# Graph attention pass: skip projection in feature layout, gate folded into the factors, reordered steps

**Trace summary.** The page is one execution under the profiler, slowest core; times in us unless marked ns, Lnnn a source line. Parts: engine busy times, 40 slices in busy tenths (PEclk is TensorE's granted clock), DMA queues, the critical chain, the costliest instruction groups (busy, mean ns, idle before and its releaser), DMA issues. The chain is left out here.

```text
span 8720.4 us, 140613 instructions
## 1 busy us (share of the span) xinstructions
PE 7470.5 (86%) x25143; PEld 3850.5 (44%) x25143; DVE 6325.8 (73%) x19140; ACT 4185.7 (48%) x8728; POOL 5601.6 (64%) x6217
## 2 busy tenths in 40 slices
PE   4899997999997999979999999799977789965554
PEld 1455554444443444446666566444422245532222
DVE  7444443567666888879888889788878878865555
ACT  0466665566665777744444444455523345510000
POOL 0677775877766777655444454477665556667777
PEclk8999998999998999976666666699955589965555
DMA  1588886555554555522222222277767778853332
GB/s 28 171 252 250 252 250 207 148 167 167 163 150 143 169 169 171 162 75 73 68 72 71 69 72 71 72 225 230 224 177 183 182 223 270 269 152 105 104 105 82
DMA packets 1347019, 1350.40 MB, mean 155 GB/s; under 512 B 310215, under 2 KB 958020, under 8 KB 1346764
## 3 DMA queue, kind: packets, MB, share of 16 engines
q1 hardware_dynamic: 1203420, 1110.74, 41.8%
q0 software_dynamic: 137984, 235.27, 11.4%
q10 hardware_dynamic: 5360, 1.99, 0.1%
HBM read 828.51 MB, written 528.35 MB: 156 GB/s over the span
## 5 line engine op out<-in xcount | busy, mean ns | idle before, releaser
L990 POOL DMA_INDIRECT conv_src_rows<-t_h,conv_at_src x784 | 823.2, 1050 | 261.6 <-issue 188.4
L1745 ACT ACTIVATE gcn_y<-bank 64x512 f32<-64x512 f32 (+1 forms) x392 | 232.9, 594 | 1375.2 <-PE bank L1682 1375.2
L1228 ACT ACTIVATE conv_phi<-bank,phi_b 128x512 f32<-128x512 f32 x588 | 402.7, 686 | 523.0 <-PE bank L1107 521.8
L1667 PE MATMUL bank<-ident,gcn_summed 128*128 128x128 f32 (+1 forms) x1568 | 339.6, 357 | 358.7 <-DVE gcn_summed L1787 348.8
L1106 PE MATMUL bank<-conv_srcT,w_src 128*128 128x512 f32 x1176 | 606.9, 598 | 5.2 <-ACT conv_srcT L1196 3.9
L1107 PE MATMUL bank<-conv_ownT,w_own 128*128 128x512 f32 x1176 | 603.9, 595 | 0.0
L1682 PE MATMUL bank<-gcn_degree,l_row 1*64 1x512 f32 (+1 forms) x784 | 595.6, 849 | 0.0
L1681 PE MATMUL bank<-gcn_agg,gcn_w 128*128 128x512 f32 (+2 forms) x784 | 580.9, 833 | 0.0
L1091 PE MATMUL bank<-conv_mean,psi_w 128*128 128x512 f32 x1176 | 554.9, 594 | 2.6 <-ACT conv_convT L1274 2.6
L1145 PE MATMUL bank<-conv_psi,psi_w 128*128 128x512 f32 x1176 | 553.4, 593 | 0.3 <-ACT conv_psi L1206 0.3
L1156 PE MATMUL bank<-conv_phi,phi_w 128*128 128x512 f32 x1176 | 553.5, 593 | 0.0
(11 more groups left out here) (346 smaller groups left out, 20038.6 us busy)
## 6 DMA issues: line engine op xcount, KB each, us to landing
conv_inv<-inv_count SPq DMA_DIRECT2D x294, 256.0 KB, 5.1
t_h<-conv_rows SPq DMA_DIRECT2D x196, 256.0 KB, 3.6
t_h<-conv_n_h SPq DMA_DIRECT2D x196, 256.0 KB, 3.4
gcn_mask<-same_next SPq DMA_DIRECT2D x392, 128.0 KB, 3.6
gcn_res_rows<-t_x SPq DMA_DIRECT2D x196, 256.0 KB, 2.9
conv_mask<-same_prev SPq DMA_DIRECT2D x196, 128.0 KB
conv_n_columns<-x_columns SPq DMA_DIRECT2D x98, 256.0 KB, 5.8
conv_n_rows<-x SPq DMA_DIRECT2D x98, 256.0 KB, 5.9
```

The costliest lines, as they stand in the source:

```text
L990: pool.indirect_dma_start(rows_[:, j * D:(j + 1) * D], None, table[:, :], bass.IndirectOffsetOnAxis(ap=index[:, j:j + 1], axis=0))\
```

**Timings so far.**

| what | us |
|---|---|
| median of 3 runs | 8731.94 (8731.45 to 8732.07) |
| the profiled execution's own time | 8722.15 |
| its span | 8720.4 |
| TensorE busy in the span | 7470.5 (86%) |
| VectorE busy | 6325.8 (73%) |
| ScalarE busy | 4185.7 (48%) |
| GpSimd busy | 5601.6 (64%) |
| attention pass | from about 3750 to about 5600 of the span |

**Task.**

```python
q = (feat @ Wq + bq).reshape(n, H, D)          # H = 4 heads, D = 32
k = (feat @ Wk + bk).reshape(n, H, D)
v = (feat @ Wv + bv).reshape(n, H, D)
a = jnp.einsum('ehd,ehd->eh', q[src], k[dst]) / jnp.sqrt(jnp.float32(D))
m = jax.ops.segment_max(a, dst, num_segments=n)
ex = jnp.exp(a - m[dst])
den = jax.ops.segment_sum(ex, dst, num_segments=n)
agg = jax.ops.segment_sum((ex / den[dst])[:, :, None] * v[src], dst, num_segments=n)
rst = agg.reshape(n, HD)
skip = feat @ Wskip + bskip
g = jax.nn.sigmoid(jnp.concatenate([skip, rst, skip - rst], axis=-1) @ Wgate + bgate)
rst = g * skip + (1.0 - g) * rst
mu = jnp.mean(rst, axis=-1, keepdims=True)
var = jnp.mean(jnp.square(rst - mu), axis=-1, keepdims=True)
rst = (rst - mu) * jax.lax.rsqrt(var + LN_EPS) * gamma + beta
rst = jnp.where(rst > 0, rst, prelu_a * rst)
# outside:
x = _layernorm(x + rst, axis=-1)
```

**Change tried.** The skip projection becomes one product in feature layout, 128x512, evicted by ScalarE with its bias and then turned back with four transposes. The gate multiplies these rows on ScalarE while they leave PSUM; one minus the gate is multiplied into the reciprocal denominators (`share`), so that VectorE adds two products (`rest`, `gated`). PReLU and residual are rewritten: GpSimd adds the own rows to the affine result (`plus`), and VectorE adds the negative part times one minus the slope, one step later than before, which also delays the second norm and the stores by one step. Own rows are turned back in the bank they came from (`b_own`). The order of operations in the steps of TensorE, ScalarE and VectorE changes, the query's eviction and both exponentials included. Cut to its core; blocks that were only moved are in part left out:

```diff
+                dve.tensor_scalar(c.prelu_gap[:, :], c.prelu[:, :], -1.0, 1.0, ALU.mult, ALU.add)
...
-        b_x1 = b_k
+        b_x1 = b_own
...
-                        affine(pool, S, c, g, normed[s], gam[s], aff[s])
-
-                run_steps(pool, step, 8, 16, 10)
+                        pool.wait_ge(S["normed"], g + 1)
+                        pool.tensor_tensor(tiles(gam[s][:, :]), tiles(normed[s][:, :]),
+                                           c.gamma_row[:, :].unsqueeze(1).to_broadcast([P, TILES, D]), ALU.mult)\
+                            .then_inc(S["scaled_gamma"], 1)
+                        pool.wait_ge(S["scaled_gamma"], g + 1)
+                        wait_from(pool, S["negative"], g - 1)
+                        pool.tensor_tensor(tiles(aff[s][:, :]), tiles(gam[s][:, :]),
+                                           c.beta_row[:, :].unsqueeze(1).to_broadcast([P, TILES, D]), ALU.add)\
+                            .then_inc(S["affine"], 1)
+                        pool.wait_ge(S["affine"], g + 1)
+                        wait_from(pool, S["residual"], g - 3)
+                        pool.tensor_tensor(plus[(u - 7) % 4][:, :], aff[s][:, :], x1_rows[(u - 7) % 4][:, :], ALU.add)\
+                            .then_inc(S["plus"], 1)
...
+                        wait_from(pe, S["own_copied"], g - 3)
                         transpose_tiles(pe, b_own, own_rows[s], c)
+                        wait_from(pe, S["skipT"], g - 2)
                         transpose_tiles(pe, b_src, src_rows[s], c).then_inc(S["turned"], 1)
...
+                    g = live(i, 1)
+                    if g is not None:
+                        s = (u - 1) % 2
+                        pe.wait_ge(S["q_done"], g + 1)
+                        pe.matmul(b_qv[:, :], c.wv[:, :], srcT[s][:, :], start=True, stop=True).then_inc(S["v_ready"], 1)
+                        pe.wait_ge(S["prod"], g + 1)
+                        wait_from(pe, S["weight_log"], g)
+                        pe.matmul(b_scores[:, :], c.head_sum[:, :], prod[s][:, :], start=True, stop=True).then_inc(S["scores"], 1)
+                    g = live(i, 0)
+                    if g is not None:
+                        s = u % 2
+                        pe.wait_ge(S["src_done"], g + 1)
+                        wait_from(pe, S["v_done"], g)
+                        pe.matmul(b_qv[:, :], c.wq[:, :], srcT[s][:, :], start=True, stop=True).then_inc(S["q_ready"], 1)
+                        pe.wait_ge(S["own_done"], g + 1)
+                        wait_from(pe, S["prod"], g)
+                        pe.matmul(b_k[:, :], c.wk[:, :], ownT[u][:, :], start=True, stop=True).then_inc(S["k_ready"], 1)
                     g = live(i, 3)
                     if g is not None:
                         s = (u - 3) % 2
@@ -2002,68 +2036,44 @@
                             pe.matmul(heads[:, j, 4:8], num[s][:, cols], c.gate_heads[:, :], start=True, stop=True)
                             last = pe.matmul(heads[:, j, 8:9], own[:, cols], c.gate_own[:, :], start=True, stop=True)
                         last.then_inc(S["heads"], 1)
-                        wait_from(pe, S["rst"], g)
+                    g = live(i, 3)
+                    if g is not None:
+                        s = (u - 3) % 2
+                        wait_from(pe, S["rest"], g)
                         transpose_tiles(pe, b_num, num[s], c).then_inc(S["num_turned"], 1)
-                        wait_from(pe, S["diff"], g)
-                        for j in range(TILES):
-                            cols = slice(j * P, (j + 1) * P)
-                            pe.matmul(b_skip[:, cols], own[:, cols], c.wskip[:, :], start=True, stop=False)
-                            last = pe.matmul(b_skip[:, cols], c.ones[0:1, :], c.bskip_row[0:1, :], start=False, stop=True)
-                        last.then_inc(S["skipped"], 1)
-                    g = live(i, 1)
-                    if g is not None:
-                        s = (u - 1) % 2
-                        pe.wait_ge(S["q_done"], g + 1)
-                        pe.matmul(b_qv[:, :], c.wv[:, :], srcT[s][:, :], start=True, stop=True).then_inc(S["v_ready"], 1)
-                        pe.wait_ge(S["prod"], g + 1)
-                        wait_from(pe, S["weight_log"], g)
-                        pe.matmul(b_scores[:, :], c.head_sum[:, :], prod[s][:, :], start=True, stop=True).then_inc(S["scores"], 1)
-                    g = live(i, 3)
-                    if g is not None:
-
+                        pe.wait_ge(S["skipT"], g + 1)
+                        wait_from(pe, S["gated"], g)
+                        transpose_tiles(pe, b_skip, skipT[s], c).then_inc(S["skipped"], 1)
                         wait_from(pe, S["own_copied"], g)
+                        if live(i, 0) is not None:
+                            pe.wait_ge(S["own_done"], g + 4)
                         transpose_tiles(pe, b_x1, ownT[(u - 3) % 4], c).then_inc(S["own_back"], 1)
-                    g = live(i, 0)
-                    if g is not None:
-                        s = u % 2
-                        pe.wait_ge(S["src_done"], g + 1)
-                        wait_from(pe, S["v_done"], g)
-                        pe.matmul(b_qv[:, :], c.wq[:, :], srcT[s][:, :], start=True, stop=True).then_inc(S["q_ready"], 1)
-                        pe.wait_ge(S["own_done"], g + 1)
-                        wait_from(pe, S["prod"], g)
-                        wait_from(pe, S["own_copied"], g - 2)
-                        pe.matmul(b_k[:, :], c.wk[:, :], ownT[u][:, :], start=True, stop=True).then_inc(S["k_ready"], 1)
+                    g = live(i, 2)
+                    if g is not None:
+                        wait_from(pe, S["skipT"], g)
+                        if live(i, 0) is not None:
+                            pe.wait_ge(S["src_done"], g + 3)
+                        pe.matmul(b_src[:, :], c.wskip[:, :], ownT[(u - 2) % 4][:, :], start=True, stop=True)\
+                          .then_inc(S["skip_product"], 1)
...
-                        act.wait_ge(S["own_back"], g + 1)
-                        wait_from(act, S["residual"], g - 3)
-                        act.copy(x1_rows[s][:, :], b_x1[:, :]).then_inc(S["own_copied"], 1)
+                        act.wait_ge(S["q_ready"], g + 1)
+                        wait_from(act, S["prod"], g - 1)
+                        act.activation(q[s][:, :], b_qv[:, :], ACT.Identity, bias=c.bq[:, :]).then_inc(S["q_done"], 1)
+                    g = live(i, 4)
+                    if g is not None:
+                        s = u % 2
+                        act.wait_ge(S["gate"], g + 1)
+                        act.wait_ge(S["skipped"], g + 1)
+                        wait_from(act, S["mixed"], g - 1)
+                        for j in range(TILES):
+                            cols = slice(j * P, (j + 1) * P)
+                            last = act.activation(gated[s][:, cols], b_skip[:, cols], ACT.Identity, scale=gate[s][:, j:j + 1])
+                        last.then_inc(S["gated"], 1)
...
+                    g = live(i, 3)
+                    if g is not None:
+                        s = (u - 3) % 4
+                        act.wait_ge(S["own_back"], g + 1)
+                        wait_from(act, S["plus"], g - 3)
+                        act.copy(x1_rows[s][:, :], b_x1[:, :]).then_inc(S["own_copied"], 1)
+                    g = live(i, 2)
+                    if g is not None:
+                        act.wait_ge(S["skip_product"], g + 1)
+                        wait_from(act, S["skipped"], g - 1)
+                        act.activation(skipT[u % 2][:, :], b_src[:, :], ACT.Identity, bias=c.bskip[:, :]).then_inc(S["skipT"], 1)
+
+                    g = live(i, 1)
+                    if g is not None:
+                        s = (u - 1) % 2
+                        act.wait_ge(S["weight_log"], g + 1)
+                        wait_from(act, S["num"], g - 1)
+                        act.activation(weight[s][:, :], weight_log[s][:, :], ACT.Exp).then_inc(S["weight"], 1)
+                        act.wait_ge(S["shrink_log"], g + 1)
+                        act.activation(shrink[s][:, :], shrink_log[s][:, :], ACT.Exp).then_inc(S["shrink"], 1)
...
-                    g = live(i, 7)
-                    if g is not None:
-                        s = (u - 7) % 2
-                        last = prelu_residual(dve, S, c, g, aff[s], neg[s], pos[s], x1_rows[(u - 7) % 4][:, :], res[s],
-                                              S["x2_rows"], ln2[s], here[:, 1, :])
+                    g = live(i, 0)
+                    if g is not None:
+                        s = u
+                        begin = isinstance(g, int) and g == 0
+                        dve.wait_ge(S["mask_in"][s], landed(g, s, 4, 16))
+                        dve.wait_ge(S["turned"], g + 1)
+                        wait_from(dve, S["own_back"], g - 3)
+                        wait_from(dve, S["own_done"], g)
```

(121 more changed lines are left out.)

47 lines of the change are left out of this document (6 added, 41 removed).

**Outcome.** The edit saved 2.4% of the run time.

The changed kernel takes 8521.24 us (median of four executions, 8518.17 to 8525.28) against 8731.69 us before (also four): a ratio of 0.9759, 95% interval 0.9742 to 0.9776, or 210 us less. The profiled execution has a span of 8523.5 us.

The account below looks back on a forecast made before the run. Neither VectorE nor TensorE was taken to lead alone; if VectorE sets the end, 1.6 us plus a small part of 1.1 us of waiting gives 1.85 us x 98 = 180 us, so 8550 us; range 8470 to 8660.

Parts of the forecast that it names:

- The wait for the product: Attention loop: VectorE waits up to 4.8 us for TensorE's product, 1.1 us a step; only a small part comes back.
- The work taken from VectorE: VectorE's attention step: net 1.5 us less work, and about 0.15 us less waiting on the positive part.
- The term of the mixing: VectorE's attention step: four mixing operations go (1.28 us), an addition the size of the weighting comes (0.71 us).
- TensorE and its clock: TensorE's attention step: some 3.3 us less work; being lighter, it may be granted a lower clock.
- The new wait of TensorE: Top of the attention step: a new wait for the skip eviction takes back about 0.9 us.
- ScalarE and GpSimd off the path: Attention step: ScalarE gains about 2.2 us, GpSimd 1.5 us; both stay below 12 us and off the path.
- The rival to the other side: Evictions through fuller ScalarE, clock 0.50, hold TensorE at some 19.5 us a step: 8800 us; chance of slower 0.09.

**Why the prediction was right, and which of its steps failed.**

The prediction said faster, 8550 us, with a range of 8470 to 8660 us; measured were 8521.24 us. The direction and the range held. The sum behind them did not: it came from less work on VectorE (1.6 us a step) and a small part (0.25 us) of a wait of 1.1 us a step, whose end it tied to TensorE. What was measured is two parts of nearly equal size. That the forecast came within 29 us is in part luck: it put the work taken from VectorE too high and the wait that ends too low, and the two errors cancel in part.

**The main causes.** Half of the gain, 109 us, is that VectorE's loop is no longer fetched anew at each of its 21 backward branches: with nothing but 32 tiny instructions put ahead of the loop of the kernel before, that kernel took 8622.8 us instead of 8731.7 us. The other half, 101.5 us from there to 8521.2 us, is VectorE's shorter program of work. From the shifted kernel of before to the changed one, VectorE's busy time between the first and the last of 98 steps falls from 1579.8 to 1478.6 us, and that stretch from 1664.6 to 1566.9 us: VectorE sets the pace, and 101 us less work shortens it by 98 us. That added work is paid shows the same: with the gate's mixing put back on VectorE, its busy time in the changed kernel rose by 158 us and the pass by 153.5 us. One thing stays open: the shifted kernel of before had TensorE busy for 1563.5 us, about as long as the changed pass lasts (1566.9 us), so this second half may also have needed the lighter TensorE; no run tried VectorE's shorter program with the old skip projection.

**The wait for the product (failed).** The prediction let VectorE's waits of up to 4.8 us, 1.1 us a step, hang on TensorE and its clock, and forecast that only a small part would come back. Nearly all of it came back: 82.3 us of these waits in the pass before, 9.7 us after, and with what they delay 109 us of the kernel's time. The profile had put these waits to no releaser ("issue"), and they came once in four steps, which is once per turn of the loop; both were there to be read. TensorE has nothing to do with them: with the bias rows of the skip projection left out, TensorE's busy time fell by 325 us in the pass and the kernel's time by 27 us, and the waits stayed at 82 us. Placing a 265-instruction loop in the changed kernel so that it began where the old one had, with two more waits a step and 24 tiny fills ahead of it, brought them back: 8658.7 us, against 8533.4 us for the same loop begun 24 instructions earlier. That run and two others with loops of 265 instructions and no pause show that length alone does not decide. That the changed kernel is free of it is a side effect: its loop is 257 instructions long and begins 32 instructions earlier.

The Trainium skill, page "Runtime: NRT & Kernel Launch", section "Instruction fetch mechanics", says that an engine's instruction memory is refilled in blocks, and that a taken branch whose target is outside the window that is held has to fetch before it can go on. The traces agree with that: the gap behind the branch is 3.8 us with the packets and 0.3 us without. The same section gives blocks of 16 KiB; the packets of this loop are of 8192 bytes, and the measurement decides.

**The work taken from VectorE (right in kind, missized).** The prediction counted 1.6 us a step less (0.15 us of it waiting), and the runs show (1579.8 - 1478.6)/97 = 1.04 us. The term of the mixing failed: four operations were to go (1.28 us) and an addition of 0.71 us to come. The four operations occupied 1.30 us a step in the kernel before and 115.9/98 = 1.18 us in the shifted one, and the addition takes 1.14 us, so of the 0.57 us expected next to nothing was won. The addition is slow because GpSimd works at that moment; with GpSimd's affine part left out it took 0.69 us. The small addition of epsilon behind the second norm's statistics also came to lie beside GpSimd, and the mean over both norms rose from 0.18 to 0.51 us. Against that, two operations on the running maxima (`before`, `shrink_log`) came out of GpSimd's way and fell from 1.10 and 1.12 us to 0.69 and 0.68 us. The reordering moved the hold-up from one pair of operations to another, which the prediction did not look at, although the profile before had the two at 1.1 us beside a like operation at 0.71 us.

Of the large operations of VectorE that ran beside GpSimd's, those that read two operands from SBUF took longer, while the one that takes an operand from PSUM (`weight_log`) kept its 0.68 us in the kernel before, where it too ran beside a GpSimd operation. The Trainium skill, page "SBUF — State Buffer", section "SBUF: two separate sides", states an exclusive lock on ports that VectorE and GpSimd share, held for a whole instruction and needed by VectorE for two SBUF inputs, against a GpSimd operation that reads SBUF. The traces agree with it in the run without the affine part, 0.69 us against 1.14 us. Why the small addition with one operand is held up as well, no run here shows.

**TensorE and its clock (direction of the load right, of the clock wrong).** TensorE's busy time fell by 506 us in the pass, or 5.2 us a step, where 3.3 us were forecast. The skip projection alone fell from 5.9 to 1.9 us a step, some 4 us less; part of the rest is the clock, as the unchanged value product took 1142 ns before and 1025 ns after. The prediction feared that a lighter TensorE would be granted a lower clock. The granted clock rose from 0.67 to 0.79 in the stretch, and it also rose in the old kernel when only the loop was moved (0.71) or only the bias rows went (0.73). No run shows why. The new wait of TensorE was expected for the evicted skip projection; it is for the copy of the own rows, some 4.8 us at a time, and VectorE sets the pace all the same.

**ScalarE and GpSimd off the path (held, barely).** Both stay under 10 us a step, with 1.7 and 0.9 us more than before where 2.2 and 1.5 us were forecast. But when GpSimd's affine part was left out as well, which took 39 us off VectorE's busy time, the kernel took 8507.7 us, only 14 us less, since VectorE began to wait for rows turned by TensorE, which waits for ScalarE.

**The rival to the other side** (evictions and a clock of 0.50 holding TensorE at 19.5 us a step, 8800 us) did not come up: the step is 16.15 us. The step before was 18.24 us by the times of its products, not 18.8 us; the count of records that the prediction divided by misses some.

**What to carry to other kernels.**

A wait without a releaser that comes once per turn of a loop can be one for the fetching of code, as it was here: count how often it comes, look at the queue of instruction packets, and move the loop by some tiny instructions before reordering any work. A loop as long as this one (265 instructions on one engine) gained or lost 1.2 to 1.5% of the kernel by a few tiny instructions ahead of it, so that a comparison of two versions should say whether both are free of the pause. Where an operation of VectorE takes 1.6 times as long as another of its shape, look what GpSimd does beside it, and check after a reordering which operation has come into its place.

**What had not been expected of the hardware.**

- Two programs with the same loop of 265 instructions, one with 24 fills of one column ahead of it, took 8658.7 and 8533.4 us; the instruction queue moved 217 and 117 packets.
- The pause at the branch costs more than its gap: 3.5 us of gap more cost 109/21 = 5.2 us of time in the old kernel, and 4.4 us of gap more (4.7 against 0.3 us) cost 125/21 = 6.0 us in the changed one.
- TensorE had a higher granted clock when busy 72% of the pass (0.79) than when busy 92% (0.67); a slower clock also lengthens its busy time, and which of the two leads is not shown.
- Four scalar-tensor-tensor operations of 128x128 took 0.36 us each beside an idle GpSimd and 0.70 us each beside its additions, with operands of the same kind.
